# Mamba layers and cross attention on one core: order of the last sums, the copy of u and two silus

### What is the reference?

```
def mamba_block(x, ...):                       # one layer; x is rmsnorm(h)
    xi, z = split(x @ ip_w.T)
    xi = silu(conv4(xi) + cb)
    dt, Bm, Cm = split(xi @ xp_w.T)
    dt = softplus(dt @ dtp_w.T + dtp_b)
    # for each channel e and state n, along t:
    #   state = exp(dt * A[e, n]) * state + dt * xi * Bm[n]
    #   y    += state * Cm[n]
    y = (y + xi * Dp) * silu(z)
    return y @ op_w.T                          # added to h
```

### What does the change do?

The sums of the last state of a unit, in step 0 of the next, are put in front of that step's chunks. At steps 15 and 31 ScalarE's copy of u is put in front of the first decay. The silu of z moves from step 31 of the unit before to step 15 of the unit itself, next to the silu of xc of the next unit, which moves from step 16 to 15, with one pair of table loads for both; in the last unit the silu of z stands alone. Chunks: "op 3" moves from step 17 to 18, "xp 1" from 18 to 19, where it stands in front of "z 0". The gate of the first tails by GpSimd moves from step 16 to 18. At the start of the kernel the first two silus share one pair of loads.

```diff
--- before.py
+++ after.py
@@ -241,9 +241,9 @@
             **{6 + c: (("cv", c),) for c in range(ET)},
             10: (("xi", 4), ("xi", 5)), 11: (("xi", 6), ("xi", 7)),
             **{8 + c: (("cv", c),) for c in range(ET, 2 * ET)},
-            16: (("op", 2),), 17: (("op", 3),), 18: (("xp", 0), ("xp", 1)),
+            16: (("op", 2),), 18: (("op", 3), ("xp", 0)), 19: (("xp", 1), ("z", 0)),
             **{20 + c: (("dt", 2 * c), ("dt", 2 * c + 1)) for c in range(ET)},
-            **{23 + c: (("z", c),) for c in range(1, 2 * ET)}, 19: (("z", 0),)}
+            **{23 + c: (("z", c),) for c in range(1, 2 * ET)}}
     FIRST = [(kind, c) for kind, n in (("ss", 2), ("xi", 2 * ET), ("cv", ET), ("z", 2 * ET), ("xp", 2),
                                        ("dt", 2 * ET)) for c in range(n)]
 
@@ -417,7 +417,7 @@
                 elif not early(i, 1):
                     add_tail(i - 1, q, STEPS - 1)
                     gate_tail(i - 1, q, 1)
-                if s == NS:
+                if s == NS + 2:
                     gate_tail(i, p, 0)
                 if s == 19 and not early(i, 1):
                     residual(i - 1)
@@ -524,11 +524,18 @@
             for s in range(STEPS):
                 todo = chunks(i, s, ahead)
                 old = (i, p, s - 1) if s else (i - 1, 1 - p, STEPS - 1)
-                for e in range(GT):
-                    if e < len(todo):
-                        chunk(i, p, todo[e], before)
-                        before = (i, todo[e])
-                    if s or not early(i, 1):
+                if s == 0:
+                    for e in range(GT):
+                        if not early(i, 1):
+                            state_sum(*old, e)
+                    for m in todo:
+                        chunk(i, p, m, before)
+                        before = (i, m)
+                else:
+                    for e in range(GT):
+                        if e < len(todo):
+                            chunk(i, p, todo[e], before)
+                            before = (i, todo[e])
                         state_sum(*old, e)
                 if not ahead:
                     beside(s)
@@ -650,11 +657,16 @@
             if early(k, 1):
                 act.wait_ge(conv_first_ok, 2)
             nc.scalar.activation(xc[p][:], xc[p][:], ACT.Silu).then_inc(xc_ok, 1)
-            nc.scalar.preload_act_table_set(LN_EXP)
 
         def silu_z(k, p):
             act.wait_ge(z_out, 2 * ET * (k + 1))
             nc.scalar.activation(sz[p][:], sz[p][:], ACT.Silu).then_inc(sz_ok, 1)
+
+        def silus(k, p):
+            if not early(k, 2):
+                silu_z(k - 1, 1 - p)
+            if not isinstance(k, int) or k < UNITS:
+                silu_xc(k, p)
             nc.scalar.preload_act_table_set(LN_EXP)
 
         def softplus(k, g, part):
@@ -706,8 +718,8 @@
                 conv_diagonals(k, (0, 1))
             elif s == 2:
                 conv_diagonals(k, (2, 3))
-            elif s == 16:
-                silu_xc(k, p)
+            elif s == 15:
+                silus(k, p)
             elif s == 21:
                 softplus(k, 0, 0)
             elif s == 22:
@@ -724,8 +736,6 @@
             elif s == 26:
                 skip_tails(k, p)
                 skip_diagonals(k)
-            elif s == 31:
-                silu_z(k, p)
 
         def unit(i, p, ahead):
             q = 1 - p
@@ -738,12 +748,12 @@
                     copy_params(i + 1)
                 if s + LEAD == STEPS and ahead:
                     current_nega(i + 1)
-                if go:
-                    decay(*nxt, 0)
                 if s == NS - 1:
                     copy_u(i, 1)
                 elif s == STEPS - 1 and ahead:
                     copy_u(i + 1, 0)
+                if go:
+                    decay(*nxt, 0)
                 for m in todo[:1]:
                     take_chunk(i, p, m)
                 if go:
@@ -753,6 +763,8 @@
                 if ahead:
                     after_step(i + 1, q, s)
                 else:
+                    if s == 15:
+                        silus(i + 1, q)
                     beside(s)
 
         o = 0
@@ -776,6 +788,7 @@
             elif m == ("xp", 0):
                 silu_xc(0, 0)
                 silu_z(0, 0)
+                nc.scalar.preload_act_table_set(LN_EXP)
             elif m == ("dt", ET):
                 for part in range(4):
                     softplus(0, 0, part)
```

### What did one profiled run look like?

The page is one execution under the profiler, slowest core; times in us unless marked ns, Lnnn a source line. Parts: engine busy times, 40 slices in busy tenths (PEclk is TensorE's granted clock), DMA queues, the critical chain, the costliest instruction groups (busy, mean ns, idle before and its releaser), DMA issues. The chain is left out here.

```text
span 2428.6 us, 22885 instructions
## 1 busy us (share of the span) xinstructions
PE 2151.9 (89%) x6128; PEld 1103.4 (45%) x6128; DVE 2155.8 (89%) x2297; ACT 1615.2 (67%) x2652; POOL 1900.8 (78%) x1202
## 2 busy tenths in 40 slices
PE   7688989898999999898989898989999997777888
PEld 5344535353535454444445453535354543343433
DVE  1799999999999999999999999999999999875552
ACT  4768585868686867777686858586867675433432
POOL 0589898989999898989898989899998989940000
PEclk9799999999989999999999899999899999888999
DMA  2443444444354344444434345342543434410000
GB/s 81 162 148 127 157 144 141 179 151 149 108 194 153 142 152 144 163 149 152 160 137 154 141 140 182 147 147 108 195 156 138 156 139 161 140 35 0 9 9 18
DMA packets 89026, 319.75 MB, mean 132 GB/s; under 512 B 14720, under 2 KB 19264, under 8 KB 88896
## 3 DMA queue, kind: packets, MB, share of 16 engines
q1 hardware_dynamic: 86256, 318.23, 37.2%
q10 hardware_dynamic: 2640, 0.06, 0.1%
HBM read 314.97 MB, written 3.28 MB: 131 GB/s over the span
## 5 line engine op out<-in xcount | busy, mean ns | idle before, releaser
L414 POOL TENSOR_TENSOR arena<-arena 128x1152 f32<-128x1152 f32 x512 | 1347.3, 2631 | 195.5 <-DVE arena L840 195.4
L840 DVE TENSOR_TENSOR_SCAN arena<-arena,ps 128x576 f32<-128x576 f32 x1024 | 1328.4, 1337 | 11.9 <-POOL arena L380 5.1
L506 PE MATMUL ps<-arena,ident 128*128 128x512 f32 x2048 | 1078.7, 640 | 130.6 <-POOL arena L414 82.3
L832 DVE TENSOR_TENSOR ps<-ps,arena 128x576 f32<-128x576 f32 x1024 | 720.4, 750 | 22.9 <-ACT ps L700 22.8
L506 PEld LDWEIGHTS ps<-arena,ident 128*128 128x128 f32 x2048 | 382.4, 199 | 522.2 <-issue 317.7
L692 ACT ACTIVATE arena<-dt,nega 128x575 f32<-128x575 f32 x512 | 378.7, 764 | 0.4
L692 ACT ACTIVATE arena<-arena,nega 128x575 f32<-128x575 f32 x512 | 376.9, 764 | 0.8 <-DVE arena L840 0.5
L496 PE MATMUL ps<-xn,w_in 128*128 128x288 f32 x1024 | 307.6, 427 | 18.8 <-ACT sz L596 10.1
L496 PEld LDWEIGHTS ps<-xn,w_in 128*128 128x128 f32 x1024 | 201.0, 199 | 184.3 <-issue 57.5
L464 PE MATMUL ps<-wexp,conv_diag 128*128 128x288 f32 x992 | 259.8, 405 | 0.0
L380 POOL TENSOR_TENSOR arena<-arena 128x128 f32<-128x128 f32 x512 | 235.4, 460 | 0.1
(11 more groups left out here) (160 smaller groups left out, 1895.8 us busy)
## 6 DMA issues: line engine op xcount, KB each, us to landing
arena<-bc_rows SPq DMA_DIRECT2D x512, 576.0 KB, 4.2
w_in<-in_w_dram SPq DMA_DIRECT2D x4, 1024.0 KB, 5.0
w_out<-out_w_dram SPq DMA_DIRECT2D x4, 512.0 KB, 4.0
arena<-w_dram SPq DMA_DIRECT2D x2, 1024.0 KB, 6.5
outT_dram<-arena SPq DMA_DIRECT2D x8, 256.0 KB, 2.0
h<-xT_dram SPq DMA_DIRECT2D x2, 768.0 KB, 8.9
bc_rows<-rstd SPq DMA_DIRECT2D x16, 72.0 KB, 1.6
h<-xT_dram SPq DMA_DIRECT2D x2, 256.0 KB, 5.0
```

The costliest lines, as they stand in the source:

```text
L414: nc.gpsimd.tensor_tensor(t[:], t[:], row, ALU.mult).then_inc(c_mul, 1)
L506: mm = nc.tensor.matmul(y_ps[:, lo:lo + MAIN], ident[:], st[s % SLOTS][:, e, 0:MAIN], start=n == 0, stop=n == NS - 1)
L832: nc.vector.tensor_tensor(dbu[:, at], u_ps[:, at], Bs[:, s % ROWS, :], ALU.mult).then_inc(dbu_ok, 1)
L840: nc.vector.tensor_tensor_scan(st[s % SLOTS][:, e, :], dA[s % SLOTS][:, e, :], dbu[:, T * e:T * e + T], 0.0, ALU.mult, ALU.add).then_inc(s ...
```

### What were the times without the change?

| | before |
|---|---|
| median of 3 runs | 2426.56 us (2425.4 to 2427.25) |
| profiled execution: its own time, and its span | 2430.32 us, 2428.6 us |
| VectorE busy (whole span) | 2155.8 us, 89% |
| TensorE busy | 2151.9 us, 89% |
| GpSimd busy | 1900.8 us, 78% |
| ScalarE busy | 1615.2 us, 67% |
| scan (VectorE, 2 for each step) | 1024 of 1337 ns |
| product (VectorE, 2 for each step) | 1024 of 750 ns |
| decay (ScalarE, 2 for each step) | 1024 of 764 ns |
| product with C (GpSimd, 1 for each step) | 512 of 2631 ns |
| granted clock of TensorE, mean | 0.944 |

### What happened to the run time?

The edit cost 1.5% of the run time.

| | before | changed |
|---|---|---|
| median | 2426.90 us (2425.40 to 2427.79, 4 runs) | 2462.09 us (2458.85 to 2468.61, 4 runs) |
| ratio to before | 1 | 1.015, 95% interval 1.0136 to 1.0164 |
| span of the profiled execution | 2428.6 us | 2457.1 us |
| granted clock of TensorE, mean | 0.944 | 0.948 |

The changed kernel is 1.5% slower, 35 us. The prediction had 2374 us, 2.2% faster.

The account below looks back on a forecast made before the run. VectorE was taken to set the pace in the 16 units, so its waits could be won: 38.8 + 13 + 2.6 = 54 us, with 2 us allowed against it, giving 2374 us, range 2366 to 2390 us.

Parts of the forecast that it names:

- The block of 6.8 us in step 15: ScalarE's two loads and two silus: hidden, as decays are three steps (11.4 us) ahead; 2 us allowed in the last unit.
- The regrouped chunks: Chunks moved to later steps: they follow the later silu and should cost nothing.
- The gate's wait of 38.8 us: VectorE's gate behind step 1, waiting for TensorE's last-state sum: 46.8 us less the final gate's 8.0 us would go.
- GpSimd's product at 1110.85: Row of the kernel before, taken as the last state's product, done 2.6 us later.
- done near 1115: TensorE's last-state sum, put first, would end near 1115, before VectorE comes to the gate at 1118.6.
- The copy of u in front of a decay: Product opening a half unit: one 0.76 us decay less ahead removes the usual 0.61 us wait, 13 us in all.
- the 2.6 us forecast for the start: Kernel start: one pair of table loads less gives 2 x 1.28 = 2.6 us.
- The slower way that the prediction named: 6.8 us block delays decays, chunks, sums; VectorE waits 4 us in 16 units, 64 us, about 2436 us; slower 0.03.

### Why was the prediction wrong?

**The main cause.** The kernel became 1.5% slower (ratio 1.015, 1.0136 to 1.0164) mainly because "op 3", the last chunk of the output projection, comes late. All chunks of a unit go through one shared PSUM bank, in a fixed order. ScalarE takes op 3 out of it 7.0 to 8.7 us after the start of the gate (VectorE's product of the first half's sum with silu(z)), where it had been 2.9 to 3.2 us. All that follows op 3 comes later, and VectorE pays at two places: it waits 26.9 instead of 4.1 us for TensorE's sums in front of scans, and 15.4 instead of 0 us for rows of B. That is 38.2 us. At the gate it won 34.0 us, but lost 24.0 us of them again behind the copy of u. The balance, 38.2 + 24.0 - 34.0 = 28.2 us, is the growth of the profiled span (28.5 us).

Two parts of the change make op 3 late, each of them alone. With nothing but the two silus moved to step 15, in front of the taking out of op 2, the kernel before became 2.16% slower (1.0199 to 1.0233); with nothing but the chunks regrouped, 2.35% (1.0217 to 1.0252). The losses do not add up: with both in place and the copy of u in front, but the sums of the last state not first, the loss was 0.92% (1.0077 to 1.0107). In the changed kernel the regrouping is what holds op 3, for TensorE waits only 4.4 us in all for the taking out of op chunks. With the old chunk order put back alone, the block of silus takes over: 56.5 us of that wait, and 2.63% against the kernel before. Only with the old order and the silus one step later, behind the taking out of op 2, did it go: TensorE waited 4.5 us for the taking out, VectorE 9.0 us for sums and 0 for rows of B, and 0.96% was left. So in the old chunk order the place of the silus costs 1.7%, not the length of their block.

**The block of 6.8 us in step 15 "should be hidden", as decays are three steps ahead: this step failed.** In the changed kernel VectorE did wait only 0.2 us for decays. But the prediction counted the slack of one product of ScalarE alone, and put the others at nothing. With op 3 in step 17, TensorE wants the bank at once, while op 2 still lies in it until ScalarE has done both silus: moved alone, the block cost 52.0 us of waiting on TensorE, VectorE's waits for sums rose from 4.1 to 29.1 us, and even those for decays from 2.6 to 18.4 us, as ScalarE in its order then waits for op 3.

**The regrouped chunks "should cost nothing": this step failed too.** The sums of step 16 wait for the gate of step 17; op 3 waited for nothing and had filled that hole on TensorE. Regrouped, it stands behind those sums. With this alone in the kernel before VectorE waited 40.2 us for sums instead of 4.1, 11.5 us for rows of B, and GpSimd 58.4 us for the softplus instead of 21.6. The rows of B come late because SyncE waits for op 3 before it reloads the output weights, and issues the rows behind the reload, at three layer starts. With the silus in step 15 the hole is gone anyway, as op 3 can't have the bank, and then it is better to let the sums go first: there the regrouping saves 1.1% (ratio 1.0263 without it, 1.015 with it).

**The gate's wait of 38.8 us would go: it went, and was paid again elsewhere.** With the sums of the last state in front of the next unit's statistics and nothing else changed, the gate's wait fell from 46.8 to 9.3 us, the wait for the copy of u rose from 22.8 to 60.4 us, and the time rose by 0.38% (1.0023 to 1.0053). So the step that counted these 38.8 us as a gain failed: the next wait took them. The reading that fits: the wait at the gate held VectorE back while the chain that prepares the next unit (statistics, norm, projection, convolution) caught up. Without it VectorE runs ahead, and meets that chain at step 15, where the copy of u stands on ScalarE behind the taking out of a convolution chunk, as in these rows of the changed kernel:

```profile
1057.97 0.50 ACT L603 ACTIVATE xc<-ps,par 128x288 f32<-128x288 f32 x1 [1.82 <-PE ps L464]
...
1059.04 1.02 ACT L712 ACTIVATE ps<-arena 128x1024 f32<-128x1024 f32 x1
...
1060.26 1.43 DVE L845 TENSOR_TENSOR ps<-ps,arena 128x576 f32<-128x576 f32 x2 [2.62 <-ACT ps L712]
```

The exchange of one wait for the other was forecast before that run and shown by it; that the lag is that of the whole chain is read from the order of the rows. In the changed kernel the statistics begin 1.3 us ahead of the next step of VectorE (1133.81, 1135.15), before they began 5.1 us ahead (1117.34, 1122.42). The chain does not make that up: from one convolution chunk to the next it takes 3.65 us, hardly less than a step of VectorE, 3.82 us (products at 1223.82 and 1227.64 in the same kernel):

```profile
1052.19 2.10 PE L464 MATMUL ps<-wexp,conv_diag 128*128 128x288 f32 x8
...
1055.84 2.09 PE L464 MATMUL ps<-wexp,conv_diag 128*128 128x288 f32 x8
```

The prediction also read a row wrongly there. It took GpSimd's product at 1110.85 for that of the last state. GpSimd gates the tails (L386) right behind the product of state 0 and the last state's tail, so the order of these rows of the kernel before shows that the last state's product is the one at 1113.86, done at 1116.5, one behind:

```profile
1113.86 2.62 POOL L414 TENSOR_TENSOR arena<-arena 128x1152 f32<-128x1152 f32 x1
...
1116.86 2.62 POOL L414 TENSOR_TENSOR arena<-arena 128x1152 f32<-128x1152 f32 x1
...
1119.44 0.45 POOL L380 TENSOR_TENSOR arena<-arena 128x128 f32<-128x128 f32 x1
1119.97 0.46 POOL L386 TENSOR_TENSOR sz<-sz,arena 128x128 f32<-128x128 f32 x1
```

So the sum could not have been done near 1115, and putting it first makes the statistics wait for GpSimd. In the changed kernel the sum of the last state waits for GpSimd too, which is why the gate still waits 0.67 us:

```profile
1131.99 1.98 PE L506 MATMUL ps<-arena,ident 128*128 128x512 f32 x4 [1.01 <-POOL arena L414]
```

**The copy of u in front of a decay would remove its wait of 0.61 us, 13 us in all: the wait grew to 46.8 us.** The copy does seem to be earlier by about one decay: 2.61 us of waiting in the changed kernel against 3.28 us with the sums first alone, where the decay of 0.76 us is in front. But the lag of the chain is larger than that. This part was not run by itself, nor was the later gate of the first tails, so their worth is not shown.

**The loads saved.** The changed kernel has 30 table loads fewer (43 instead of 73), a load takes 1.28 us in every row, and ScalarE did 43 us less work (1615.2 to 1572.1). The Trainium skill has the same cost, about 1283 ns (ScalarE: Activation LUTs, What ACT_TABLE_LOAD costs); the trace agrees. No gain from it is seen. Of the 2.6 us forecast for the start nothing came: VectorE's first scan begins 28.5 us after the first of these loads in both kernels (45.40 to 73.95 before, 44.35 to 72.89 after). Elsewhere ScalarE, busy 67% of the time before, does not set the pace in sum, only in places.

**The slower way that the prediction named**, waits of VectorE of 4 us in each unit by delays of decays, chunks and sums behind the block of silus, had part of the mechanism (not the regrouping, nor the wait that replaces the gate's), and slower was given 3 in 100. The measured growth is 35 us in 16 units, 2.2 us each, after the gate had given back 34 us.

The Trainium skill says that independent groups of matmuls should rotate through different PSUM banks, so that the emptying of one overlaps the next (Perfetto Trace Analysis, Matmuls). A trace agrees on the price of not doing so: with only the silus moved to step 15, TensorE waited 52.0 us in 14 units until an op chunk was taken out of the one bank. A second bank for the chunks was not tried.

What stays open is how the 1.5% divides among the parts, since they act on one chain and don't add up; what the silus one step later would do with the chunks regrouped, which was not run; and whether one pair of loads can pay at all: with the block behind the taking out of op 2, VectorE waited 28.0 us for the silu of z.

### What carries over to other kernels?

Before long work is moved on an engine, list all that this engine does behind it in program order, and find the one with the least slack; a block that is hidden for the work made three steps ahead is not hidden for a PSUM bank that others wait for. A wait of the engine that sets the pace is a gain only if the chains that run beside it have slack too: compare their time per step (here 3.65 us with 3.82 us) and look at which wait comes next. Parts of a change that touch one chain have to be run one at a time and in pairs; here two that cost 2.2% and 2.4% alone cost 0.9% together (with the copy of u in front as a third).

### What did the runs show of the hardware?

The instructions of VectorE took the same time in both kernels (scan 1337 ns before, 1336 ns after; product 750 and 749 ns), and the mean granted clock was 0.94 to 0.95 in all profiled executions. What VectorE lost is waiting.

TensorE's clock has a small part in how late op 3 is. In the unit shown above TensorE had idled 2.29 us for the gate, and behind the first sums the granted clock was 0.50, the lower of the two levels (1.2 GHz), for 3.4 us:

```profile
1070.60:1074.00 3.40, 3.40 (x5) 1.32 (x4) 3.40 (x4) 2.68 (x5) 1.49 (x3) 0.50 0.51 172
```

There op 3 was taken out 8.7 us after the gate's start. In the next such unit, after the same idle time of 2.29 us, the clock stayed at 1.00 (1200.8 to 1204.3), and it was 7.0 us. The same stretch of the kernel before, with 1.01 us of idle time in front, had 1.00.
